# Packing a half row block ahead of a step's sixteen pair products, in a two-layer graph network

## The diff under test

In each step of `body` on the matrix engine, the block that packs the next half row block moves ahead of the one that does the pair products. All instructions and waits stay; the order of the three pieces in a step goes from pair products, pack, multiply to pack, pair products, multiply. Turns without pair products issue the same order as before.

```diff
--- before.py
+++ after.py
@@ -813,17 +813,17 @@
 
                 def body(turn, pair=None):
                     for r in range(2 * NB):
+                        if r < 2 * NB - 1:
+                            if not (first(turn) and r + 1 < PACKED):
+                                pack(turn, r + 1)
+                        elif not last_turn(turn):
+                            pack(turn + 1, 0)
                         if pair is not None:
                             for one in blocks_at(pair, r):
                                 multiply_block(*one)
                             if last_turn(turn) and r == 7:
                                 for half in range(2):
                                     multiply_block(pair, 1, 1, half)
-                        if r < 2 * NB - 1:
-                            if not (first(turn) and r + 1 < PACKED):
-                                pack(turn, r + 1)
-                        elif not last_turn(turn):
-                            pack(turn + 1, 0)
                         if first(turn) and r < 2:
                             pe.wait_ge(h_ready[r], 1)
                             pe.wait_ge(consts_ready, 2)
```

## The computation

```python
def reference(x, adj, weight_w, weight_a, bias):          # x: 8192 x 64, adj: 8192 x 8192 int32
    h = maximum(layernorm(x), 0.0)
    x = x + matmul((adj == 1).astype(float32), h) + h      # layer 0
    h = maximum(layernorm(x), 0.0)
    wh = h @ weight_w                                      # layer 1, attention over the edges
    e = leaky_relu((wh @ a_src)[:, None] + (wh @ a_dst)[None, :], 0.01)
    attention = softmax(where(adj > 0, e, -1e9), axis=1)
    return x + attention @ wh + bias
```

## Baseline

| | |
|---|---|
| median of 3 runs | 1339.76 us (1335.71 to 1341.36) |
| the profiled execution's own time | 1332.14 us |
| its span | 1330.4 us |
| PE, DVE, ACT busy | 92%, 83%, 69% |
| HBM read | 287.76 MB |
| granted clock of the matrix engine, mean | 0.984 |
| packs (L732) x4096 | 121.3 us busy |
| layer 0 products (L749) x4096 | 371.7 us busy |
| pair products (L806) x1408 | 128.2 + 128.4 us busy |

### Its profile

How to read it: one execution, slowest core, us unless ns; L and a number is a source line. 1 busy time by engine, 2 the same in 40 slices (tenths; PEclk the granted TensorE clock), 3 DMA queues, 4 the chain that set the end, 5 groups by cost and what they waited for, 6 DMA issues and landing times. The chain is left out here.

```text
span 1330.4 us, 42949 instructions
## 1 busy us (share of the span) xinstructions
PE 1218.7 (92%) x16749; PEld 1194.7 (90%) x16749; DVE 1100.9 (83%) x2264; ACT 913.0 (69%) x1942; POOL 189.0 (14%) x139
## 2 busy tenths in 40 slices
PE   0778778899999999999999989999999999999997
PEld 0777768899999999999999889999999999999997
DVE  7778887999989999999998659888888877677766
ACT  5534233557565756575657979999888888998880
POOL 3101110221022202220220511111111110000000
PEclk9899999899999999999999989999999999999999
DMA  9899999999999999999994011111111110000000
GB/s 352 296 419 414 420 421 419 381 406 410 410 395 409 417 407 410 412 420 410 407 410 176 6 65 42 41 40 40 40 40 40 47 39 18 14 18 17 10 2 10
DMA packets 61706, 304.20 MB, mean 229 GB/s; under 512 B 7536, under 2 KB 25392, under 8 KB 28848
## 3 DMA queue, kind: packets, MB, share of 16 engines
q1 hardware_dynamic: 47888, 287.73, 53.9%
q10 hardware_dynamic: 13728, 15.19, 3.2%
HBM read 287.76 MB, written 15.14 MB: 228 GB/s over the span
## 5 line engine op out<-in xcount | busy, mean ns | idle before, releaser
L405 PE MATMUL psum<-gparts,arena 128*128 128x195 bf16 x6656 | 574.2, 248 | 12.5 <-DVE arena L389 6.8
L405 PEld LDWEIGHTS psum<-gparts,arena 128*128 128x128 fp8e4 x6656 | 572.0, 97 | 14.4 <-issue 13.5
L749 PE MATMUL psum<-arena 128*128 128x192 bf16 x4096 | 371.7, 251 | 11.2 <-DVE arena L522 7.6
L749 PEld LDWEIGHTS psum<-arena 128*128 128x128 fp8e4 x4096 | 346.8, 100 | 14.8 <-issue 12.5
L509 DVE TENSOR_SCALAR arena<-arena 128x2048 fp8e4<-128x2048 int32 x246 | 309.0, 1277 | 42.5 <-DMA arena<-adj 39.3
L354 ACT ACTIVATE arena<-arena,sd 128x512 int8<-128x512 f32 x432 | 267.6, 707 | 32.1 <-DVE arena L386 23.4
L354 ACT ACTIVATE pair_sign<-arena,sd 128x512 int8<-128x512 f32 x416 | 257.5, 707 | 16.3 <-DVE arena L386 16.3
L904 ACT ACTIVATE arena<-psum 128x512 uint16<-128x512 f32 x128 | 77.1, 603 | 226.4 <-PE psum L732 226.3
L732 PEld LDWEIGHTS psum<-pack,arena 128*128 128x128 fp8e4 x4096 | 116.2, 97 | 86.7 <-issue 86.1
L732 PE MATMUL psum<-pack,arena 128*128 128x16 bf16 x4096 | 121.3, 169 | 74.6 <-DVE arena L509 60.3
L362 DVE TENSOR_SCALAR arena<-words 128x512 uint16<-128x512 uint16 (+1 forms) x424 | 97.4, 302 | 92.9 <-PE psum L405 88.3
(11 more groups left out here) (137 smaller groups left out, 841.1 us busy)
## 6 DMA issues: line engine op xcount, KB each, us to landing
arena<-adj SPq DMA_DIRECT2D x256, 1024.0 KB, 8.3
partial_sums<-gparts ACTq DMA_DIRECT2D x44, 195.0 KB, 7.0
arena<-partial_sums SPq DMA_DIRECT2D x11, 780.0 KB, 4.5
arena<-s_row SPq DMA_DIRECT2D x16, 256.0 KB, 3.6
wh_rows<-arena ACTq DMA_DIRECT2D x16, 130.0 KB, 8.5
gparts<-x SPq DMA_DIRECT2D x2, 1024.0 KB, 8.2
arena<-x ACTq DMA_DIRECT2D x16, 128.0 KB, 11.1
x_rows<-arena ACTq DMA_DIRECT2D x16, 128.0 KB, 9.0
```

What stands on the lines that cost most here:

```text
L405: last = nc.tensor.matmul(psum[:, 4 * par + b, g * 3 * DE:(g + 1) * 3 * DE], m[:, slot, (h % 2) * HC + k, b * P:(b + 1) * P].bitcast(FP8), ...
L749: last = nc.tensor.matmul(psum[:, bank, 0:3 * D], m8[:, t, :], h_parts[:, tt, :, :].rearrange("p c d -> p (c d)"), start=False, stop=(tt = ...
```

## A guess before measuring

In the pair turns nothing was taken to bound alone: matrix engine, vector engine and stream stand close together. The sum was 1339.8 - 2 + 5 = 1343 us; 1342.5 us was predicted, range 1333 to 1353.

## Timing with the edit

Change in run time: +0.82%.

| | before | after |
|---|---|---|
| median | 1337.39 us (1331.92 to 1341.36, 8 runs) | 1347.96 us (1345.86 to 1351.23, 8 runs) |
| ratio of after to before | | 1.0082, 95% interval 1.0064 to 1.0100 |
| the profiled execution | 1332.14 us | 1346.46 us |
| its span | 1330.4 us | 1344.7 us |

The changed kernel is slower by 10.6 us. The two profiled executions lie 14.3 us apart, since the one of before was among its quickest; so their rows are used for where the time goes, and the medians for how much.

The account below looks back on a forecast made before the run.

Parts of the forecast that it names:

- the outcome called likeliest: Whole kernel: time within 0.5% of before, chance 0.56, against 0.14 for faster and 0.30 for slower.
- the turn of the cycle: Matrix engine steps, pair turns: packs keep their times; main product and all behind it come about 1.3 us later after a pack.
- the chain that carries the cost: Behind step 4's main product: transposes, ScalarE's copy, eight signs, split; about 1.2 us later in 11 turns, 13 us vector time.
- waiting for the stream would absorb it: Vector engine: its 10.3 us of waits for the stream take in most of the 13 us, leaving +5 us.
- The term of +5: Vector engine, pair turns: cost kept from the later sign chain after stream waits absorb most of 13 us: +5 us.
- a gain of 2 us from waits removed on the matrix engine: Pair turns: unpack waits (3.7 us) and mask waits (3.5 us) vanish; those 7.2 us are worth at most half: -2 us.

## Afterwards

### Why the prediction had the direction and a quarter of the size

**The cause.** The kernel became 10.6 us slower (1337.39 to 1347.96 us) because in step 4 of each pair turn sixteen pair products now stand between the pack and the four transposes. ScalarE waits for these transposes in program order, ahead of the eight instructions that compute signs; the vector engine's split, which parts the kept words by these signs, waits for them; and the vector engine's next clamp, which turns the streamed numbers into fp8 and so frees the stream's buffers, comes behind the split. The split's wait for the signs grew from 2.4 to 13.6 us, by 11.2 us, about the time lost. With the changed order kept and only step 4's pair products put behind the transposes, the kernel took 1338.74 us and the wait was 2.1 us. With the old order kept and only the transposes late, it took 1350.23 us against 1337.38 and the wait was 14.8 us. With the changed order and ScalarE's copy of the transposed rows moved behind the signs it took 1336.70 us, and the split did not wait for signs at all.

**The number.** The prediction named 1342.5 us, some 3 us slower than before, with a range of 1333 to 1353. 1347.96 us lies in the range, but the loss is 10.6 us, and the outcome called likeliest, no change beyond 0.5%, did not come. The small loss forecast was the sum of two terms, -2 and +5 us, that were both mis-sized.

**Right: the turn of the cycle.** The prediction held that a pack still starts at the later of its clamp and one cycle after the last pack, so that only the main product and what hangs behind it shift, by about 1.3 us. In two step 4s the transposes followed their pack after 3.52 us before and 4.90 us after, 1.38 us more. That the packs themselves kept their times is shown only as far as the kernel's time goes: with the sign chain out of the way the changed order was 0.2% slower, which the intervals do not tell from nothing. The Trainium skill, page "TensorE: Matmul & The Clock Gate", section "Step-by-step: what each phase is for", says that only weight loads are pulled ahead and matmuls stay in program order. The trace agrees: the packs waited 28.0 us for clamps with the pair products held behind them.

**Right: the chain that carries the cost, and its raw size.** Transposes, copy, signs, split was named, with some 13 us of added vector time in eleven turns; 11.2 us came in the ten turns whose step 4 lies between 230 and 690 us.

**Wrong: that waiting for the stream would absorb it.** The prediction let the 10.3 us in which the vector engine waited for the stream take in most of the 13 us and kept +5. Nothing was absorbed: 11.2 us more of waits for signs cost 10.6 us, and with the transposes alone late 12.4 us more of them cost 12.9 us (1350.23 less 1337.38). So the term of +5 measured about 11. The sums of waits for the stream do not show it: they were 17.9 us after the change and 10.9 us with the transposes alone late, but also 18.4 us with step 4's pair products back behind the transposes, and 17.7 us with the old order and the copy moved behind the signs, neither of which lost time.

Why nothing was absorbed is argued, not tested. The queue that issues the stream's 256 transfers waited for a clamp 242 times (changed kernel, whole run):

```profile
SPq L444 <- DVE arena L509: 542.9, 242, 14.0
```

So a transfer was issued when a clamp had freed its buffer, and a late clamp is followed by a late issue; then the wait for a landing is not slack of the vector engine. Nor does the stream look to be at a limit of its own in the changed kernel: it moved 412 GB/s from 60 to 230 us and 396 in the pair turns, where the kernel before moved 417 and 408. The Trainium skill, page "Perfetto Trace Analysis", section "Identifying the Most-Contended Engine", judges DMA by HBM utilization and not by occupancy, as sixteen engines make occupancy misleading. The trace agrees: the share stood at 1.01 and 1.00 while the rate fell by 3%.

**Wrong: a gain of 2 us from waits removed on the matrix engine.** The pair products' wait for their masks did vanish (3.5 us before, 0.3 us for another reason after), and that for the unpack fell from 3.7 to 2.9 us. But no time came of it: with the sign chain out of the way in both orders, the changed order cut these two waits from 7.6 to 1.9 us and was 2.2 us slower, not faster (1336.70 against 1334.46 us), while the packs' waits for clamps rose from 12.0 to 24.9 us. The matrix engine waited for the vector engine at one place or at the other. With the two terms set right (0 in place of -2, the whole 11.2 in place of 5) the sum is 1339.8 + 11.2 = 1351.0 on the median that the prediction started from, or 1348.6 on the later one of 1337.39; 1347.96 was measured.

**The rival that looked as good.** The pack's own wait for its clamp grew more than any other, from 10.0 to 28.0 us, and reads like the cause. It was not: with 24.9 us of it and no wait for signs the kernel was as quick as before (1336.70 us). Most of the growth came with the pack's new place (12.0 to 24.9 us, with no wait for signs in either kernel); a part follows late clamps, as with the old order and late transposes it reached 18.6 us. What the place costs by itself is about 0.2% by the medians (1336.70 against 1334.46 us with the copy moved in both), which the intervals do not tell from nothing.

### What to carry to other kernels

When pieces of a step are put in another order, list what other engines wait for behind each piece, and follow the small ones: here four transposes of 0.60 us together, not the 2.80 us product, carried the loss, because an engine that works in program order waited for them ahead of work that somebody else needed. Do not count an engine's wait for a stream as a cushion where the engine itself frees the stream's buffers. Of two waits that grow together, the larger need not be the one that costs; undo the source of each alone to find out.

### What the runs showed that was not expected

The matrix engine, busy 96% of the stretch before (441.31 of 460 us), could wait much longer for clamps at no cost that the runs resolve. With ScalarE's copy moved behind the signs in both kernels, its waits for the vector engine were 19.6 us in the old order and 26.8 in the changed one (the packs' share 12.0 and 24.9), and the two profiled executions lie 1.1 us apart (1337.97 and 1339.08 us). Being the busiest engine did not make its waits count one for one.

And the 2.4 us of waits at the split in the kernel before had a price of their own. Taking them away by moving one copy of 0.59 us per turn behind the signs made it quicker by 0.31% (0.13 to 0.49%, or 1.7 to 6.6 us), and by 2.9 us by the medians (1334.46 against 1337.38 us), so by about the waits or a little more.
